# Second-quad features in two halves, maker buffers at both ends of them, last tiles one after another

**Trace summary.** The page is one execution under the profiler, slowest core; times in us unless marked ns, Lnnn a source line. Parts: engine busy times, 40 slices in busy tenths (PEclk is TensorE's granted clock), DMA queues, the critical chain, the costliest instruction groups (busy, mean ns, idle before and its releaser), DMA issues.

```text
span 624.6 us, 12076 instructions
## 1 busy us (share of the span) xinstructions
PE 601.4 (96%) x4292; PEld 475.7 (76%) x4292; DVE 412.7 (66%) x842; ACT 359.0 (57%) x1026; POOL 286.1 (46%) x344
## 2 busy tenths in 40 slices
PE   9999999999999999999998797999999999999995
PEld 8678887888887978878877585876777677767663
DVE  4365766777677767776767955675586658556644
ACT  5665756666665767666757844554455545544351
POOL 0728189889775777849557541064002100200111
PEclk9999999999999999999999998999999999999998
DMA  9612002615242042112132287535806741684011
GB/s 320 232 69 101 2 2 102 177 58 179 80 136 68 3 146 79 47 34 79 46 116 82 109 197 194 178 76 136 211 17 163 218 93 31 155 218 69 2 67 68
DMA packets 34571, 68.09 MB, mean 109 GB/s; under 512 B 14160, under 2 KB 16336, under 8 KB 33744
## 3 DMA queue, kind: packets, MB, share of 16 engines
q1 hardware_dynamic: 29296, 52.51, 29.2%
q0 software_dynamic: 4928, 14.29, 7.5%
q10 hardware_dynamic: 288, 0.52, 0.3%
HBM read 42.14 MB, written 13.93 MB: 90 GB/s over the span
## 4 chain that ended last, share of the span: by engine, by line
PE 88%; DVE 5%; SPq 2%; ACT 2%; DMA 1%; issue 1%; POOL 0%; DVEq 0%; POOLq 0%; ACTq 0%
PE bank L464 16%; PE bank L466 14%; PE bank L465 14%; PE bank L651 8%; PE bank L1516 8%; PE bank L639 5%; PE bank L673 5%; PE bank L1491 4%; PE bank L1418 2%; SPq L1449 2%; PE bank L659 1%; PE bank L1538 1%; PE bank L690 1%; PE bank L563 1%; DMA features_by_group<-features_by_cell 1%
## 5 line engine op out<-in xcount | busy, mean ns | idle before, releaser
L840 ACT ACTIVATE probs<-bank,minus_max 128x256 f32<-128x256 f32 x256 | 118.4, 486 | 38.8 <-DVE minus_max L1007 38.6
L1007 DVE TENSOR_REDUCE minus_max<-bank 128x2 f32<-128x512 f32 x128 | 79.5, 683 | 46.3 <-PE bank L639 46.3
L1709 DVE TENSOR_TENSOR hidden<-bank,silu 128x512 f32<-128x512 f32 x64 | 44.1, 689 | 45.5 <-PE bank L466 29.2
L1018 DVE COPY probsT<-bank 128x512 f32<-128x512 f32 x96 | 59.9, 679 | 19.7 <-PE bank L651 19.6
L651 PE MATMUL bank<-ident,probs 128*128 128x128 f32 x512 | 62.5, 273 | 3.1 <-ACT probs L840 3.1
L651 PEld LDWEIGHTS bank<-ident,probs 128*128 128x128 f32 x512 | 57.0, 140 | 7.3 <-ACT probs L840 5.0
L1662 ACT CAST hidden_hi_lo<-hidden 128x512 fp32r<-128x512 f32 x64 | 39.8, 622 | 38.6 <-DVE hidden L1709 37.7
L1656 ACT ACTIVATE silu<-bank 128x512 f32<-128x512 f32 x64 | 38.1, 595 | 40.6 <-PE bank L466 40.0
L1713 DVE TENSOR_TENSOR hidden_hi_lo<-hidden,hidden_hi_lo 128x512 fp32r<-128x512 f32 x64 | 44.4, 694 | 22.8 <-ACT hidden_hi_lo L1662 22.0
L1795 POOL TENSOR_TENSOR ffn_var_eps<-ffn_mean_var,constants 128x4 f32<-128x4 f32 x3 | 0.6, 198 | 123.8 <-DVE ffn_mean_var L1743 123.8
L1516 PE MATMUL bank<-hidden_hi_lo,down_raw 64*128 64x512 f32 x384 | 55.9, 409 | 0.8 <-DVE outs_T L1722 0.6
(11 more groups left out here) (203 smaller groups left out, 1596.2 us busy)
## 6 DMA issues: line engine op xcount, KB each, us to landing
features_by_group<-features_by_cell SPq DMA_DIRECT2D x128, 128.0 KB, 2.3
ctx_squared_T<-in_ctxT SPq DMA_DIRECT2D x8, 512.0 KB, 5.6
xres<-in_x SPq DMA_DIRECT2D x8, 512.0 KB, 4.6
makers_out<-makers_rounded SPq DMA_DIRECT2D x9, 416.0 KB, 4.8
xin_T<-in_xT SPq DMA_DIRECT2D x7, 512.0 KB, 4.0
x<-x_rows SPq DMA_DIRECT2D x7, 512.0 KB, 5.0
x_in<-x SPq DMA_DIRECT2D x14, 256.0 KB, 2.9
x_residual<-x POOLq DMA_DIRECT2D x3, 1024.0 KB, 6.8
```

What stands on the lines that cost most here:

```text
L840: inc(nc.scalar.activation(probs[:, g, t, :], S[g][:, t * T:(t + 1) * T], ACT.Exp, bias=nmax[:, g, t:t + 1], accum_out=rsum[:, t, g:g + 1] ...
L1007: inc(nc.vector.tensor_reduce(nmax[:, g, :], S[g][:].rearrange("p (t k) -> p t k", t=TT), AX.X, ALU.max, negate=True), "max")
L1018: inc(nc.vector.tensor_copy(probsT[:, g, :, :], S[g][:].rearrange("p (k t) -> p k t", k=2)), "ptv")
L1709: inc(nc.vector.tensor_tensor(hm[:], U[:], sg[:], ALU.mult), "hm")
```

**Old kernel.**

| | before |
|---|---|
| time, median of 3 runs (lowest, highest) | 626.44 us (625.42, 626.60) |
| the profiled execution: its own time / its span | 626.51 us / 624.6 us |
| TensorE busy | 601.4 us, 96% of the span |
| VectorE / ScalarE / GpSimd busy | 412.7 / 359.0 / 286.1 us |
| TensorE waits for DMA of `features_by_group`, whole span | 4.3 us, one wait |
| TensorE waits at L1418 for VectorE's `features_by_cell`, whole span | 1.7 us, four waits |
| SyncE's 16 loads of the last block's residual rows (L2044) | issued from 562.26 on, over 9.91 us |
| GpSimd idle before the variance of the third block (L1795 at 590.25) | 41.51 us |

**Computes.**

```python
x = _layernorm(x + attn(x, Wq, Wk, Wv, Wo, Wdown, Wup))          # 16 heads, rank 32
x = _layernorm(x + xattn(x, ctx, ctx, decay))                    # q * decaying sum of k * v
gate_w = spline_reconstruct(gate_cp, 2048, 512)
up_w   = spline_reconstruct(up_cp, 2048, 512)
down_w = spline_reconstruct(down_cp, 512, 2048)
inter  = silu(x @ gate_w.T) * (x @ up_w.T)
x = _layernorm(x + inter @ down_w.T)
```

**Change tried.** The maker matrices of jobs 3 and 4 lie at the front of the second quad's first half (groups 4 and 5), those of jobs 5 and 6 at the back of its second half (groups 6 and 7). SyncE sends the first half's features for all four cells, waiting in block 0 only for jobs 3 and 4, and then the second half's, waiting for jobs 5 and 6. The last quad's feature products stand one in each half step, so the last two come half a step later. At the end GpSimd splits the residual rows into a rounded part and the rest, TensorE adds them in two fp32r products per tile instead of one fp32 product, and the output products go tile by tile in the order 0, 2, 1, 3, with statistics and stores in the same order; ScalarE normalizes three of the tiles, VectorE the last.

```diff
@@ -401,7 +401,8 @@
     mk_dn += [sb("makers_out3", [P, MAKER], F32R, late)[:]]
     sb("unused_too", [P, 192], F32, late)
     behind_features = feat[:, QUAD:NG, :, :].rearrange("p g h b -> p (g h b)")
-    mk_dn += [behind_features[:, i * MAKER:(i + 1) * MAKER] for i in range(4)]
+    HALF = QUAD // 2 * 2 * BLK
+    mk_dn += [behind_features[:, at:at + MAKER] for at in (0, MAKER, 2 * HALF - 2 * MAKER, 2 * HALF - MAKER)]
 
     x2T = sb("x2T_hi_lo", [P, 2, KT, BLK], F32R, late)
     x2in = sb("x2_in", [P, 2, D], F32, late)
...
@@ -410,11 +411,12 @@
     by_poly = sb("down_by_moment", [P, 2, 2, D], F32R, late)
     mom = sb("moments_hi_lo", [P, 2, 2, BLK], F32R, late)
     by_segment = [by_segment_0, sb("by_segment1", [P, Q * JT, P], F32R, late)]
-    sb("unused_three", [P, Q * JT, P], F32, late)
+    ident_r = sb("ident_rounded", [P, P], F32R, late)
+    sb("unused_three", [P, (Q * JT - 1) * P], F32, late)
     sg = sb("silu", [P, BLK], F32, late)
     res = sb("x2_residual", [P, BT, D], F32, late)
 
-    res1 = by_cell[:, 0:2, :, :].rearrange("p c h b -> p (c h) b").bitcast(F32)
+    res1, res1_hi = (by_cell[:, 2 * i:2 * i + 2, :, :].rearrange("p c h b -> p (c h) b") for i in range(2))
 
     def r1_of(b):
         return r1b if b % 2 == 0 else r1a
...
@@ -1442,8 +1444,8 @@
         sp.wait_ge(s["fl"], NFT * n + CELLS * q + c + 1)
         if n:
             wait(sp, "u", JT * (STEPS * (n - 1) + Q + g // 2 + 1))
-        elif g == QUAD and c == 0:
-            sp.wait_ge(s["ws"], 2 * NG + 7)
+        elif g in (QUAD, QUAD + 2) and c == 0:
+            sp.wait_ge(s["ws"], 2 * NG + 5 if g == QUAD else 2 * NG + 7)
         elif g == c == 0:
             wait(sp, "k", 4 * B)
         sp.dma_start(feat[c * SLOTS:(c + 1) * SLOTS, g, :, :].bitcast(F32),
...
@@ -1540,22 +1542,32 @@
                 if k == 2:
                     inc(last, "db" if pair else "kap")
 
+    def pool_last_residual(pool):
+        pool.wait_ge(s["fres1"], 16 * len(RUNS))
+        inc(nc.gpsimd.tensor_copy(ident_r[:], ident[:]), "resh")
+        for t in (2, 0, 1, 3):
+            inc(nc.gpsimd.tensor_copy(res1_hi[:, t, :], res1[:, t, :].bitcast(F32)), "resh")
+        for i, t in enumerate((2, 0, 1, 3)):
+            pool.wait_ge(s["resh"], 2 + i)
+            inc(nc.gpsimd.tensor_tensor(res1[:, t, :], res1[:, t, :].bitcast(F32), res1_hi[:, t, :].bitcast(F32), ALU.subtract), "resh")
+
     def pe_last_residual(pe, t):
         if t == 2:
             wait(pe, "fl", NFT * NB)
-            wait(pe, "fres1", 16 * len(RUNS))
+            pe.wait_ge(s["resh"], 1 + 2 * BT)
         elif t == 0:
             pe.wait_ge(s["hm"], JT * STEPS * NB)
         elif t == 3:
             wait(pe, "mol", 2 * NB)
-        nc.tensor.matmul(bank[4 + t], ident[:], res1[:, t, :], start=True, stop=False)
-
-    def pe_last_outs(pe, q):
-        wait(pe, "yqd" if q % 2 else "yqa", 2 * (NB - 1) + q // 2 + 1)
-        for t in range(BT):
+        for h, part in enumerate((res1_hi, res1)):
+            nc.tensor.matmul(bank[4 + t], ident_r[:], part[:, t, :], start=h == 0, stop=False)
+
+    def pe_last_outs(pe, t):
+        for q in (0, 1, 2, 3):
+            if t == 0:
+                wait(pe, "yqd" if q % 2 else "yqa", 2 * (NB - 1) + q // 2 + 1)
             last = nc.tensor.matmul(bank[4 + t][:, q * P:(q + 1) * P], yq[:, q, t * P:(t + 1) * P], ident[:], start=False, stop=q == Q - 1)
-            if q == Q - 1:
-                inc(last, "pm")
+        inc(last, "pm")
 
     def pe_outs(pe, n, t):
         if t == 0:
...
@@ -1567,12 +1579,13 @@
             last = nc.tensor.transpose(Dn[2 + t % 2][:, q * P:(q + 1) * P], yq[:, q, t * P:(t + 1) * P], ident[:])
         inc(last, "pm")
 
+    LAST = (0, 2, 1, 3)
     OWN = {4: F, 5: Dn[0], 6: Dn[1], 7: F}
     AHEAD = {(1, 1, 0): 0, (2, 0, 0): 1, (2, 1, 0): 2, (3, 0, 0): 3, (3, 1, 0): 4, (4, 0, 0): 5, (4, 1, 0): 6, (5, 0, 0): 7,
-             (7, 0, 0): 8, (7, 0, 1): 9, (7, 1, 0): 10, (8, 0, 0): 11}
+             (7, 0, 0): 8, (7, 1, 0): 9, (8, 0, 0): 10, (8, 1, 0): 11}
 
     FIRST_AHEAD = {(2, 1, 0): 0, (2, 1, 1): 1, (3, 0, 1): 2, (3, 1, 0): 3, (3, 1, 1): 4, (4, 0, 0): 5, (4, 1, 0): 6, (5, 0, 0): 7,
-                   (7, 0, 0): 8, (7, 0, 1): 9, (7, 1, 0): 10}
+                   (7, 0, 0): 8, (7, 1, 0): 9}
 
     def turn_of(n, st, j, at):
 
...
@@ -1646,7 +1659,7 @@
             pe_turn(pe, n, st, j, 1)
             if n == st == 0 and j == 1:
                 pe_features(pe, 0, 7, OWN[7])
-            if (n, st, j) == (NB - 1, 6, 1):
+            if (n, st, j) == (NB - 1, 7, 0):
                 pe_last_residual(pe, 2)
 
     def act_silu(act, n, st, j):
...
@@ -1849,10 +1862,10 @@
             for j in range(JT):
                 pe_raw(pe, NB - 1, STEPS - 1, j)
             pe_polynomials(pe, NB - 1, 1)
-            pe_last_residual(pe, 1)
-            pe_last_residual(pe, 3)
-            for q in range(Q):
-                pe_last_outs(pe, q)
+            for t in LAST:
+                if t % 2:
+                    pe_last_residual(pe, t)
+                pe_last_outs(pe, t)
 
         @block.scalar
         def _(act):
...
@@ -1893,8 +1906,8 @@
             act_outs(act, NB - 1, 0)
             act_outs(act, NB - 1, 2)
             act.wait_ge(s["out"], 16 * BT * (NB - 1))
-            for t in range(2):
-                wait(act, "nm", BT * (NB - 1) + t + 1)
+            for i, t in enumerate(LAST[:3]):
+                wait(act, "nm", BT * (NB - 1) + i + 1)
                 inc(nc.scalar.activation(res[:, t, :], bank[4 + t], ACT.Identity, bias=fnm[:, t:t + 1], scale=frstd[:, t:t + 1]), "yout")
 
         @block.vector
...
@@ -1926,17 +1939,17 @@
             dve_moments(dve, NB - 1, 1)
             dve_outs(dve, NB - 1, 1)
             dve_outs(dve, NB - 1, 3)
-            for t in range(BT):
-                wait(dve, "pm", BT * (NB - 1) + t + 1)
+            for i, t in enumerate(LAST):
+                wait(dve, "pm", BT * (NB - 1) + i + 1)
                 inc(nc.vector.bn_stats(fst6[:, t, :], bank[4 + t]), "bn")
-                dve.wait_ge(s["bn"], BT * (NB - 1) + t + 1)
+                wait(dve, "bn", BT * (NB - 1) + i + 1)
                 inc(nc.vector.bn_aggr(fmv[:, t, :], fst6[:, t, :]), "mv")
-                dve.wait_ge(s["mv"], BT * (NB - 1) + t + 1)
+                wait(dve, "mv", BT * (NB - 1) + i + 1)
                 inc(nc.vector.tensor_scalar(fve[:, t:t + 1], fmv[:, t, 1:2], EPS, None, ALU.add), "ve")
-            for t in range(2, BT):
-                wait(dve, "rstd", NB + t)
-                wait(dve, "out", 16 * BT * (NB - 1))
-                inc(nc.vector.tensor_scalar(res[:, t, :], bank[4 + t], fmv[:, t, 0:1], frstd[:, t:t + 1], ALU.subtract, ALU.mult), "ylast")
+            wait(dve, "rstd", NB + BT - 1)
+            wait(dve, "out", 16 * BT * (NB - 1))
+            t = LAST[3]
+            inc(nc.vector.tensor_scalar(res[:, t, :], bank[4 + t], fmv[:, t, 0:1], frstd[:, t:t + 1], ALU.subtract, ALU.mult), "ylast")
 
         @block.gpsimd
         def _(pool):
...
@@ -1969,17 +1982,19 @@
             pool_norm2(pool, B - 1)
             pool_res(pool, 0)
             for n in range(NB - 1):
+                if n == NB - 2:
+                    pool_last_residual(pool)
                 pool_rstd(pool, n)
                 for t in range(BT):
                     pool_out(pool, n, t)
                 if n < NB - 2:
                     pool_res(pool, n + 1)
-            for t in range(BT):
-                pool.wait_ge(s["mv"], BT * (NB - 1) + t + 1)
-                pool.wait_ge(s["ve"], NB + t)
+            for i, t in enumerate(LAST):
+                wait(pool, "mv", BT * (NB - 1) + i + 1)
+                wait(pool, "ve", NB + i)
                 inc(nc.gpsimd.tensor_tensor(frstd[:, t:t + 1], fve[:, t:t + 1], half[:, 2, 0:1], ALU.pow), "rstd")
-                if t < 2:
-                    pool.wait_ge(s["rstd"], NB + t)
+                if i < 3:
+                    wait(pool, "rstd", NB + i)
                     inc(nc.gpsimd.tensor_scalar(fnm[:, t:t + 1], fmv[:, t, 0:1], frstd[:, t:t + 1], -1.0, ALU.mult, ALU.mult), "nm")
             pool.wait_ge(s["out"], 16 * BT * (NB - 1))
 
...
@@ -2012,9 +2027,10 @@
                     sp_features(sp, 0, g, c)
             for k in range(7, 10):
                 sp_makers_out(sp, k)
-            for c in range(CELLS):
-                for g in range(QUAD, NG):
-                    sp_features(sp, 0, g, c)
+            for half_ in range(2):
+                for c in range(CELLS):
+                    for g in range(QUAD + 2 * half_, QUAD + 2 * half_ + 2):
+                        sp_features(sp, 0, g, c)
             sp_makers_out(sp, 10)
             for t in range(3):
                 sp_x2in(sp, 1, t)
...
@@ -2041,12 +2057,12 @@
             for g in range(QUAD, NG):
                 sp.wait_ge(s_feat[g], 16 * CELLS * NB)
             for at, to, size_ in RUNS:
```

(12 more changed lines are left out.)

**Effect.** Change in run time: -1.4%.

With the change the kernel takes 616.88 us (median of 4 runs, 616.18 to 620.05) beside 626.03 us for the kernel before, run beside it: ratio 0.9859, 95% interval 0.9839 to 0.9880, that is 8.8 us less (7.5 to 10.1). The profiled execution took 616.18 us, its span is 614.4 us; the span before was 624.6 us, so the two traces differ by 10.2 us, a little more than the medians.

A forecast was written before the change was run, and what follows sets the result against it. The prediction took TensorE, busy 96% of the span, to set the time. From 626.4 us it took off 6.5, 0.8 and 4.0, about 615.1 us, and forecast 615.2 us, range 612.0 to 619.5.

The forecast's parts named there:

- the wait for the second quad: Where TensorE first needs the second quad's features: the 4.3 us wait and slow clock behind it go, 6.5 us.
- the feature products one per half step: At the feature products: about half of TensorE's 1.7 us of waits for VectorE goes, 0.8 us.
- the end: At the kernel's end: shorter residual products and earlier statistics put the last variance near 616.6 instead of 620.62, 4.0 us.
- the slow stretch: Behind the 4.3 us wait: TensorE's six microseconds at granted clock 0.55 go with the wait, about 2.7 us.
- GpSimd's nine operations: GpSimd's new operations fit into its 41 us idle stretch if the residual rows land by about 577.
- The way to the other side: GpSimd splits late, ScalarE waits for the third block's normalization, TensorE behind it; early gain lost to VectorE's chain: about 629 us.

The follow-up runs named there:

- the early part alone: The kernel before with only makers of jobs 3 to 6 at both ends of the second quad and its features sent half by half: 623.40 us, again 624.65 us.

**Why the total was right and two of its three terms were not.**

Forecast were 615.2 us, measured 616.88. The forecast had three terms: the wait for the second quad of features (groups 4 to 7), the feature products one per half step, and the end. Each run alone, these parts gained 1.7 to 2.3, 3.4 and 3.6 us, together about what the whole change gained (8.8 us); forecast were 6.5, 0.8 and 4.0. Two errors of opposite sign nearly cancelled: that the total came so close is luck.

**The end (forecast 4.0 us, measured 3.6 alone).** This mechanism was right, and its size nearly. Alone, the residual split into two rounded parts and the tiles completed in turn took the kernel from 626.53 to 622.77 us; in the traces 3.1 us of that and 3.5 us of the whole change's gain lie at the end, the rest of the part alone in a slow stretch of TensorE's clock that happened to be shorter. With the whole change the first statistics start 1.49 us after the first product behind the polynomials (the block's last products with the down weights) instead of 4.92 us. A small sum was left out: while GpSimd splits the residual, one VectorE operation took 1.62 us instead of 0.69 us in the trace of this part alone, and up to 0.98 us in that of the whole change.

**The wait for the second quad (forecast 6.5 us, kept 3.7 in the trace of the whole change, about 2 alone).** The first half of the argument held: the 4.3 us wait and the stretch at half the clock went, and half a step later TensorE was 5.9 us ahead of the kernel before. The step that failed was to let the rest of the block move up with it by the same amount. TensorE's needs moved up by 6.4 us, but SyncE's queue still takes 10 us for the sixteen feature transfers, and the loads of the second block's tokens (`x_in`) behind them were issued only 2.36 us earlier. So these tokens, which before had landed ahead of need, are now waited for 2.9 us. Nearly 2.2 us of the gain went there. Pulling those loads ahead of the second half of the features gained nothing: the next maker matrix was then waited for 3.9 us and the kernel took 619.87 us. Moving a 512 KB load of GpSimd's queue out of the stretch did help: the wait fell to 1.3 us and the ratio from 0.9859 to 0.9820. The new limit is what the DMA engines move between 384 and 392, at a DMA share of 0.91 to 1.05 in windows of 2 us. The Trainium skill ("Trainium Kernel Development and Optimization", section "Key Constraints") says that transfers issued from the SyncE, ScalarE and GpSimd queues share the same 16 engines and interleave; the load that landed after 3.5 us instead of 5.1 us once GpSimd's was gone agrees.

**The clock behind a wait.** The forecast counted the slow stretch as given back with the wait. It was, at that place. But the new wait can bring it again: in a trace of the early part alone TensorE stood for 3.0 us and then worked at a granted clock of 0.60 and 0.54 for four microseconds (mostly the lower level, 1.2 GHz), and kept 2.4 us of the early gain instead of 3.7; in the trace of the whole change it stood for 2.9 us and the clock stayed at 1.00. The runs of the early part alone spread from 623.1 to 625.9 us, with mean granted clocks of 0.997 at the fast end and 0.990 at the slow one. One execution of the whole change took 620.05 us at 0.997, the other three 616.18 to 616.89 us at 1.000; there is no trace of the former, so what held it is not shown.

**Feature products one per half step (forecast 0.8 us, measured 3.4 alone).** This was the mis-sized term. The forecast halved the 1.7 us that the table of waits gave to TensorE's matrix products. In each of three blocks 1.1 us went, of which the listed wait is 0.5. Each wait also bares the weight load behind it (a product of 0.72 us instead of 0.62, and a later start of the one after it), and a second product per block came late through its weight load alone, which in that table stands in other rows, those of the weight loads: 5.1 us over eight waits, of which 1.1 us over two are left with the whole change.

**GpSimd's nine operations** were forecast to fit if the residual rows landed by 577; they landed by 569.2, the operations ended at 578.15, and GpSimd was asked for the third block's normalization at 583.70. The way to the other side, a late split that stops ScalarE, didn't come; what was lost of the early gain went to the wait for the loads, not to VectorE's chain.

The main cause of the measured 9 us is thus threefold: 3.4 us from the feature products in separate half steps, 3.1 to 3.6 us from the end, and 1.7 to 3.7 us from the earlier features (1.7 to 2.3 alone, where the clock fell behind the new wait in the one trace; 3.7 in the trace of the whole change, where it didn't), the rest of whose gain went into that wait for the loads behind them.

**What to carry to other kernels.**

When a wait for a transfer goes, look at the transfers that stand behind it in the same queue, and at the loads that other queues start by the same signals: ask for each whether its issue moves up as far as its use does. Look at the rows of the weight loads' waits beside those of the products, since a product can come late with no wait in a row of its own; but price a short wait by how much later the next step starts, not by the idle time of either row (here 1.7 and 5.1 us were listed, and 3.3 us went). Where a term is guessed as a share of a row, run that part by itself: here a right total hid an early part worth a quarter to little over half of its forecast and a side part worth four times its own.

**What the runs showed of the hardware.**

A standstill of about 3 us may or may not lower TensorE's clock: granted 1.00 after 2.9 us in one trace, 0.60 and 0.54 after 3.0 us in another; after 3.9 to 4.3 us it fell in every trace that has such a standstill, but not by as much: behind the same 4.3 us the windows from 388, 390 and 392 had 0.50, 0.50 and 0.89 in one trace and 0.59, 0.55 and 1.00 in another, and the half steps behind them differed by about 0.9 us. The Trainium skill ("TensorE: Matmul & The Clock Gate", section "Part 1: The HAM clock gate (the "warmup" mystery)") says that the number of slow products at the start of a kernel varies from run to run; behind a wait inside the kernel, ten executions of the early part alone, with mean granted clocks of 0.990 to 0.997, agree. A 256 KB load took 3.5 us to land with a 512 KB load of GpSimd's queue out of the way, and 5.1 us beside it. A VectorE subtraction of two SBUF tiles took 1.62 us beside GpSimd's subtractions in one trace and 0.93 us in another, instead of 0.69 us.
